# Decay columns of the scans moved from SBUF to a PSUM bank, with four other tiles changing banks

### What is the reference?

```python
# the scan, in every layer: k = v = side, r = x
tf = sigmoid(sum(time_emb, -1))
decay = exp(-exp(w))[None, :] * (0.5 + 0.5 * tf)
ek = exp(minimum(k, 30.0)); ekv = ek * v
def step(carry, x):
    a, b = carry
    ekv_t, ek_t = x
    a = a * decay + ekv_t
    b = b * decay + ek_t
    return ((a, b), (a, b))
_, (nf, df) = lax.scan(step, init, (ekv_t, ek_t))
_, (nb, db) = lax.scan(step, init, (ekv_t, ek_t), reverse=True)
num = nf + nb - ekv + exp(minimum(u + k, 30.0)) * v
den = df + db - ek + exp(minimum(u + k, 30.0))
out = sigmoid(r) * (num / maximum(den, 1e-08)) * (0.8 + 0.2 * tf)

# layer 0's feed-forward part, 8 experts of width 176, the best two of each token
shared = silu(xf @ w_shared1) @ w_shared2
top_k_probs, top_k_idx = top_k(softmax(xf @ w_router), 2)      # then normalized
routed = sum over e of comb[:, e:e + 1] * (silu(xf @ w1[e]) @ w2[e])
x = x + shared + routed
```

### What does the change do?

`dec` becomes 8 columns of PSUM bank 6 instead of an SBUF tile; what used bank 6 in layer 0 moves: the third group of `spread_ps` and `comb_ps` to bank 0, `logit_ps` to bank 4. Two of the totals and the fillers of one stretch move from bank 0 to bank 3. The transpose of `comb3` waits for the shared activations to have been read from bank 0. Sizes, counts and the order on every engine stay.

```diff
--- before.py
+++ after.py
@@ -123,7 +123,6 @@
         gates = sb("gates", [P, LAYERS, CH, TOK])
         tf = sb("tf", [P, 8])
         dec0 = sb("dec0", [P, 2, LAYERS * CH])
-        dec = sb("dec", [P, LAYERS * CH])
 
 
         t0 = sb("t0", [P, CH * TOK])
@@ -178,10 +177,14 @@
 
         up_ps = [ps[:, 0, 0:TOK], ps[0:SHORT, 0, TOK:2 * TOK]] + [
             ps[:, 1 + r // PER_BANK, (r % PER_BANK) * TOK:(r % PER_BANK + 1) * TOK] for r in range(ROUTED)]
-        spread_ps = [ps[:, 4 + r // PER_BANK, (r % PER_BANK) * TOK:(r % PER_BANK + 1) * TOK] for r in range(ROUTED)]
-        logit_ps = ps[:, 6, 384:384 + EXPERTS]
-        comb_ps = ps[0:PARTS, 6, 400:400 + TOK // 2].bitcast(BF16)
-        total_ps = [ps[:, b, at:at + 1] for b, at in ((0, 500), (0, 501), (5, 500))]
+        SPREAD_BANKS = (4, 5, 0)
+        spread_ps = [ps[:, SPREAD_BANKS[r // PER_BANK], (r % PER_BANK) * TOK:(r % PER_BANK + 1) * TOK]
+                     for r in range(ROUTED)]
+        logit_ps = ps[:, 4, 384:384 + EXPERTS]
+        comb_ps = ps[0:PARTS, 0, 400:400 + TOK // 2].bitcast(BF16)
+
+        dec = ps[:, 6, 0:LAYERS * CH]
+        total_ps = [ps[:, b, at:at + 1] for b, at in ((3, 500), (3, 501), (5, 500))]
         down_ps = ps[:, 7, 0:C]
 
         num0_ps = ps[:, 3:6:2, 0:TOK]
@@ -627,7 +630,7 @@
             dve.wait_ge(ld_rest, 16)
             nc.vector.tensor_scalar(k_min_rest[:], k_rest[:], LIMIT, None, ALU.min).then_inc(k_min, 1)
             after(share_of_decay)
-            nc.vector.tensor_scalar(dec[:], dec0[:, 1], tf[:, 5:6], None, ALU.mult).then_inc(decays, 1)
+            nc.vector.tensor_scalar(dec, dec0[:, 1], tf[:, 5:6], None, ALU.mult).then_inc(decays, 1)
             shift(0, 1)
             scan_forward(0, 0)
             nc.vector.tensor_scalar(out_half, tf[:, 3:4], 0.1, 0.4, ALU.mult, ALU.add).then_inc(out_scale, 1)
@@ -717,7 +720,7 @@
                 r = bank_tiles(b)
                 nc.vector.tensor_tensor(h[:, SHARED + r.start:SHARED + r.stop].rearrange("p r t -> p (r t)"),
                                         act[:, r.start:r.stop].rearrange("p r t -> p (r t)"),
-                                        ps[:, 4 + b, 0:len(r) * TOK], ALU.mult).then_inc(weighted, 1)
+                                        ps[:, SPREAD_BANKS[b], 0:len(r) * TOK], ALU.mult).then_inc(weighted, 1)
 
             weigh(0)
             scan_forward(2, 1)
@@ -967,6 +970,7 @@
                 for r in bank_tiles(b):
                     if r == TURN_AT:
                         pe.wait_ge(comb_split, 1)
+                        pe.wait_ge(act_done, SHARED)
                         pe.wait_ge(ld_const, 32)
                         nc.tensor.transpose(comb_ps, comb3[:], idb).then_inc(comb_turned, 1)
                     mm = up_rest(SHARED + r)
@@ -998,7 +1002,7 @@
 
             for signal, value, count in ((x_ready, 1, 2), (tanh_ready, 1, 3), (y_ready, 1, 5), (rms, 1, 2)):
                 pe.wait_ge(signal, value)
-                warm(count, 6)
+                warm(count, 3)
             turn_y(1)
             turn_gate(2)
             pe.wait_ge(y_copied, 1)
```

### Where does the old version spend its time?

The page is one execution under the profiler, slowest core; times in us unless marked ns, Lnnn a source line. Parts: engine busy times, 40 slices in busy tenths (PEclk is TensorE's granted clock), DMA queues, the critical chain, the costliest instruction groups (busy, mean ns, idle before and its releaser), DMA issues.

```text
span 67.7 us, 1096 instructions; the slowest of 8 cores (65.3 to 67.7 us)
## 1 busy us (share of the span) xinstructions
PE 55.8 (82%) x365; PEld 47.4 (70%) x366; DVE 55.2 (82%) x150; ACT 36.4 (54%) x68; POOL 17.1 (25%) x29
## 2 busy tenths in 40 slices
PE   3984298999995699999989669599989986998640
PEld 3973278887994566778869349289979975797520
DVE  0229999749999997999478998999979997998920
ACT  5407805032863399707529688748997944333000
POOL 2007500044460007500098003001990403000000
PEclk9999755555799985556999999999999999999999
DMA  0977999999999779999999952000000000000002
GB/s 0 110 190 142 250 268 292 310 323 320 347 347 269 174 192 293 295 310 394 399 399 380 348 232 111 10 15 0 0 0 0 0 0 0 0 0 10 5 0 77
DMA packets 3658, 11.53 MB, mean 170 GB/s; under 512 B 636, under 2 KB 1836, under 8 KB 2884
## 3 DMA queue, kind: packets, MB, share of 16 engines
q1 hardware_dynamic: 3652, 11.46, 54.8%
HBM read 11.33 MB, written 0.13 MB: 169 GB/s over the span
## 4 chain that ended last, share of the span: by engine, by line
PE 36%; DVE 36%; issue 9%; DMA 5%; POOL 5%; ACT 4%; SPq 1%; DVEq 0%
PE ps L935 14%; PE ps L891 6%; DVE mix L534 5%; DMA k_own<-in_k_own_in 5%; DVE back L538 4%; POOL raw L316 3%; PE ps L1084 3%; DVE st L587 2%; DVE bonus L523 2%; DVE hid L808 2%; DVE z L787 2%; DVE act L858 2%; PE ps L947 2%; PE ps L916 2%; PE ps L950 2%
## 5 line engine op out<-in xcount | busy, mean ns | idle before, releaser
L891 PE MATMUL ps<-ones 128*128 128x128 f32 x148 | 21.3, 300 | 4.8 <-DVE mix L534 1.7
L891 PEld LDWEIGHTS ps<-ones 128*128 128x128 f32 x148 | 19.5, 209 | 6.1 <-DVE mix L534 1.8
L538 DVE TENSOR_TENSOR_SCAN back<-row,dec 128x255 f32<-128x255 f32 x16 | 11.6, 764 | 0.0
L935 PE MATMUL ps<-dn_w,h 128*128 128x256 f32 (+1 forms) x26 | 9.6, 530 | 0.0
L916 PE MATMUL ps<-y,up_w 128*128 128x128 f32 (+1 forms) x52 | 9.0, 336 | 0.0
L916 PEld LDWEIGHTS ps<-y,up_w 128*128 128x128 f32 (+1 forms) x52 | 7.9, 231 | 0.7 <-issue 0.6
L316 POOL TENSOR_SCALAR raw<-raw,w_inv 128x2048 f32<-128x2048 f32 (+1 forms) x3 | 5.1, 1703 | 11.1 <-DVE w_inv L575 6.0
L935 PEld LDWEIGHTS ps<-dn_w,h 128*128 128x128 f32 (+1 forms) x26 | 6.5, 267 | 1.8 <-issue 0.5
L534 DVE TENSOR_TENSOR_SCAN mix<-dec,row 128x128 f32<-128x128 f32 x16 | 6.8, 467 | 0.0
L304 POOL TENSOR_TENSOR bonus<-bonus,k_own 128x256 f32<-128x256 f32 x4 | 3.0, 754 | 8.5 <-ACT bonus L371 8.5
L392 ACT ACTIVATE w_abs_out<-raw 128x1024 bf16<-128x1024 f32 (+2 forms) x4 | 4.6, 1151 | 0.0
(11 more groups left out here) (164 smaller groups left out, 101.4 us busy)
## 6 DMA issues: line engine op xcount, KB each, us to landing
raw<-in_l_w SPq DMA_DIRECT2D x2, 1024.0 KB, 16.8
gate_raw<-in_w_gate SPq DMA_DIRECT2D x2, 1024.0 KB, 24.2
rows<-in_rows_in SPq DMA_DIRECT2D x1, 1536.0 KB, 24.8
lin_raw<-in_w_lin SPq DMA_DIRECT2D x1, 1024.0 KB, 28.0
dn_w<-in_w_dn SPq DMA_DIRECT2D x1, 896.0 KB, 11.4
up_w<-in_w_up SPq DMA_DIRECT2D x1, 688.0 KB, 7.6
up_w<-in_w_up SPq DMA_DIRECT2D x1, 512.0 KB, 9.3
dn_w<-in_w_dn SPq DMA_DIRECT2D x1, 512.0 KB, 8.9
```

Source lines behind the costliest of these rows:

```text
L538: return nc.vector.tensor_tensor_scan(back[:, c, k, 0:T - 1][:, ::-1], row[:, c, k, 1:T][:, ::-1], decay(l, c, T - 1), 0.0, ALU.add, ALU.mult)
L891: nc.tensor.matmul(ps[:, bank, 0:P], ones[:], ones[:], start=True, stop=True)
L935: return nc.tensor.matmul(down_ps, h[0:n, k], dn_w[0:n, k], start=(k == 0), stop=(k == UPT - 1))
```

### How long did it take before?

| | |
|---|---|
| time, median of 3 runs (range) | 69.12 us (69.12 to 69.93) |
| span of the profiled execution, slowest core (all cores) | 67.7 us (65.3 to 67.7) |
| mean granted TensorE clock of that core | 0.874 |
| TensorE matmuls busy | 55.8 us (82%) |
| VectorE busy | 55.2 us (82%) |
| ScalarE busy | 36.4 us (54%) |
| GpSimd busy | 17.1 us (25%) |
| chain of waits: TensorE / VectorE / issue / DMA / GpSimd / ScalarE | 36 / 36 / 9 / 5 / 5 / 4% |
| scans: 16 forward (L534) / 16 backward (L538) | 6.8 us / 11.6 us busy |

### What did the forecast say?

VectorE's chain was taken to bound the kernel until 23.6 us, then TensorE until 34.3 us. Gains of 0.96 and 1.02 us, less 0.3 for PSUM reads and 0.1 for the cap, gave 1.6 us: 67.5 us, range 66.0 to 68.8.

### What happened to the run time?

The kernel now needs 4.2% less time.

| | before | after |
|---|---|---|
| time, median | 69.46 us (69.12 to 69.93, 4 runs) | 66.23 us (65.83 to 66.74, 4 runs) |
| ratio, 95% interval | | 0.9577 (0.952 to 0.9635) |
| span of the profiled execution, slowest core (all cores) | 67.7 us (65.3 to 67.7) | 64.1 us (63.4 to 64.1) |

The account below looks back on a forecast made before the run.

Parts of the forecast that it names:

- VectorE's scans no longer wait for GpSimd: Scans beside GpSimd operations: with the decay in PSUM they read one SBUF tensor and were expected to run without stretching.
- The start: Two scans begun at 6.21 us beside GpSimd: 1.76 us should fall to 0.80, removing 0.96 us on the chain.
- The backward pair of layer 1: Two scans begun at 19.21 us beside GpSimd: 2.36 us should fall to 1.34, removing 1.02 us on the chain.
- took off 0.1 us: At the transpose of the expert weights: TensorE, only 0.7 us ahead of VectorE, may cap the second gain; 0.1 us deducted.
- The cost of reading PSUM: About ten scans on the chain: reading PSUM may add some 30 ns to each, 0.3 us given back.
- is busy without a gap until 34.3 us: TensorE after the expert weights are spread at 23.6 us: no gaps, so VectorE's losses before then last to the end.
- either way: TensorE's clock: its shorter gaps may move it up or down, with no term in the sum, only covered by the range.

### Why was the prediction right in direction and too small in size?

Predicted were 67.5 us and a gain of 1.6 us; measured were 66.23 us and 2.9 us by the ratio (0.9577 of 69.46 us), inside the range of 66.0 to 68.8 us but near its lower end. Means are over the eight cores of the profiled executions.

**The main cause, as predicted: VectorE's scans no longer wait for GpSimd.** A scan with row data and decay both in SBUF was held up by GpSimd's operations; with the decay in PSUM it reads one SBUF tensor and is not. With the decay columns alone put back in SBUF, every bank move kept, the kernel took 69.99 us for 66.23 us, no less than before the change (ratio 1.0058, 1.0012 to 1.0104), so the bank moves bring nothing. It is GpSimd that holds them: with GpSimd's sum cut to one column and the decay still in SBUF, a backward pair took 1.27 us for 2.36 us. The Trainium skill, "SBUF — State Buffer", section "SBUF: two separate sides", says that VectorE and GpSimd share one pair of SBUF ports under an exclusive lock, held for a whole instruction and taken by a VectorE operation with two SBUF inputs against a GpSimd operation that reads SBUF. The traces agree in both directions: the scan of 0.67 us begun 0.04 us after GpSimd's 1.27 us sum took 1.78 us, and GpSimd's 128x512 rounding took 0.99 us beside scans with the decay in SBUF and 0.69 us beside scans with it in PSUM.

**The start, predicted 0.96 us (a stretched pair of forward scans).** From layer 0's first forward pair to its second every core took 3.16 to 3.69 us before and takes 2.64 to 2.95 us after, 0.74 us less in the mean. The second pair starts at 8.85 us for 9.60 us in the mean, though not earlier on every core: one gains 0.01 us and one loses 0.36 us, since their first pair started later. Only two cores of before had the stretched forward pair from which the term was read; on the others a backward scan or a small operation beside it was stretched instead. The term held by its cause, and its size was 0.2 us too large.

**The backward pair of layer 1, predicted 1.02 us.** It takes 1.25 us for 2.36 us, 1.11 us. The prediction took off 0.1 us because TensorE would be the later one at the expert weights: they are spread 1.67 us earlier in the mean, 0.17 us short of the 1.84 us that the start and the pair gave. On six of the eight cores TensorE no longer waits for VectorE before the spread, on the other two 0.22 and 0.38 us; before, seven cores waited 0.60 us.

**The cost of reading PSUM, predicted 0.3 us.** There is none: on the slowest cores forward scans take 401 ns at the median before and 398 ns after, backward ones 670 and 659 ns. The 30 ns had been taken from two additions, one with a PSUM input; it does not carry over to scans. So up to the spread of the weights the sum came close (1.6 us for 1.67 us) partly by luck: a start 0.2 us too large made up for most of a cost of 0.3 us that is not there.

**The step that failed: TensorE "is busy without a gap until 34.3 us" was taken as a stretch of fixed length.** The prediction held that TensorE has no gap from the spread of the expert weights to 34.3 us, so that only what came before could gain. From the spread to the sum into x the cores took 9.64 us in the mean before (32.88 less 23.24) and take 8.43 us after, 1.21 us that the sum had left out. Two things are in it, 0.53 us of VectorE's and 0.68 us of the clock's (an estimate: had the four cores below with a low clock taken the 8.96 us of the other four, the mean would have been 8.96 us):

- Layer 2's four backward scans also met GpSimd and took 2.88 to 2.93 us; they take 2.41 us. On four of the eight cores this lay on the path, as the stretch took 8.96 us there with TensorE waiting 1.27 us for VectorE at its end. With these four scans alone back on SBUF the stretch took 8.96 us again on seven of the eight cores. The prediction read one core, on which TensorE hid it.
- On the other four the down projection ran partly at the lower clock, its 18 main records (fp32 matmuls of one shape) in 5.7 to 6.5 us instead of 4.13 us. After the change no core of the profiled execution does. The prediction named the clock only as something the range holds "either way". It had a direction: VectorE's stalls were TensorE's gaps (0.73 and 0.60 us on the slowest core). With fillers in these gaps and nothing else changed, the records took 4.13 us on all eight cores. With only one backward pair of layer 1 made to wait again, they took 5.75 to 6.56 us on five cores, three of which had idled 2.88 us before, and the kernel took 68.88 us: 2.65 us lost (2.3 us by the ratios) for a stretch of 1.1 us.

The clock is the amplifier and not the cause: with the gaps filled but the scans still stalled, the kernel took 69.34 us for 69.53 us, ratio 0.9986 (0.995 to 1.0021). It also spreads the cores: in the four runs of the changed kernel the slowest core ended 0.65 us behind the median one in the mean, with the one pair put back 1.3 us.

**Given back.** 0.3 us on the slowest core, 0.14 us in the mean: an operation of layer 1 with two SBUF inputs (`y_gam`) now overlaps GpSimd's rounding of the weights for longer, 0.96 us for 0.65 us. On the four cores of before whose down projection kept the full clock it took 0.95 to 0.97 us already. From the sum into x to the end the cores still took 0.2 us less in the mean, as on three cores of before 20 filler records ahead of layer 2's turn of y took 4.0 to 4.13 us, on the other five and on all cores of after 2.5 to 2.6 us. What brings the lower clock on there was not isolated, but the rows put both places together. In the profiled execution of before, seven cores waited 0.60 us for VectorE before the spread of the weights; each then had the lower clock once, four in the down projection and three in these fillers, while the eighth waited 0.17 us and had it in neither. With the decay back in SBUF five cores waited 0.59 or 0.60 us, and two had it in the down projection and three in the fillers; the other three waited at most 0.48 us and had it in neither. After the change the wait was at most 0.38 us, and no core had it. Not every run keeps to this: with GpSimd's sum cut to one column, a core that had waited 0.47 us had it in the fillers, and with the gaps filled two cores did.

Not tried: the decay in PSUM with every other tile left in its bank. TensorE writes all eight banks while scans read the decay, so two engines would meet in one bank. The Trainium skill, "PSUM — Partial Sum Buffer", section "PSUM bank collisions raise a hardware error", says that this ends in an error and is not arbitrated; no run here shows it.

### What carries over to other kernels?

A VectorE operation with two SBUF inputs beside a busy GpSimd is longer than its work: compare the maximum of a group with its median, and look at what GpSimd does in the long ones. If one input is small and reused, put it in PSUM, in a bank that no other engine touches meanwhile. Where TensorE waits on such a chain before a long run of fp32 matmuls, count the clock as well: a stall of 1.1 us moved this kernel by over 2 us, since the slowest of the eight cores was one whose clock fell.

### What did the runs show of the hardware?

- The granted clock in the records can be wrong. The slowest core of the profiled execution after is listed at a clock of 1.000, but the first four up matmul records took 1.20 us on it at 12.47 us, as on cores listed at 0.50 there; on a core that did run at the full clock the same four took 0.69 us:

```profile
12.47 1.20 PE L919 MATMUL ps<-y,up_w 128*128 128x128 f32 x4
```

```profile
11.44 0.69 PE L925 MATMUL ps<-y,up_w 128*128 128x128 f32 x4
```

  The first is that core, the second core 4 of the kernel with layer 1's backward scans in SBUF. The duration of matmuls of one shape is the safer reading. The Trainium skill, "TensorE: Matmul & The Clock Gate", section "Seeing it yourself", warns that these records have been unreliable; the trace agrees.
- A higher clock can hurt. Core 4 of the kernel with layer 1's backward scans in SBUF finished its first up matmuls early, idled 2.88 us for VectorE, fell to the lower clock and became the slowest core (67.1 us for 64.4 us on a core that had run at the lower clock first). The three cores of that execution whose first four up records took 0.69 us ended at 65.7 to 67.1 us, the other five at 64.3 to 65.8 us.
- A one-input operation is held up too: in the kernel after, the clamp of `k_rest` (128x256, one SBUF input) took 0.84 us on the slowest core, begun 0.03 us after a product of GpSimd's of 0.72 us, and 0.28 us on the slowest core of before, where it ended before GpSimd began.
